# A 3x3 convolution on Trainium2: half of the tile rows of steps two and three computed as six row products, and every step of the schedule placed anew

## What was changed

The first convolution of steps two and three (s = 1 and 2) computes its second half (units 2 and 3, the rows near the middle of the image) by the same algorithm as the second convolution: VectorE spreads rows of `xs` into six planes, TensorE makes three units of products, ScalarE drains them, VectorE merges them into `t`, and ScalarE then adds the bias and takes the relu in place (rectify). Step one and the first halves stay direct. That is 16 of 48 halves. The weights for it, `sw`, are made on VectorE at the start. A half keeps its four gaps in the order: two units of two parts each before, three units and one empty gap where it is short. All steps of spread, merge, rectify and attention have places in new tables, given as a gap with a fraction that orders steps within the gap. The final relu of a pair also waits for the DMA that adds `dx`.

```diff
...
+SHORT = ({(1, 1), (2, 1)}, {(1, 1), (2, 1)}, {(1, 1), (2, 1)})
+
+
+def is_short(a, s, h):
+
+    return (s, h) in SHORT[table_of(a)]
+
+
@@ the order of units and the places of the steps @@
 GAPS = []
 for _it in range(ITERATIONS):
     _gap = 0
     for _nth, _phase in enumerate(phases(_it)):
         if _nth in (0, 3, 4):
-            for _b in range(BLOCKS):
-                GAPS += [(_it, _gap + 2 * _b + _sub, _phase and (*_phase, _b), _sub) for _sub in range(2)]
-            _gap += 2 * BLOCKS
+            for _h in range(HALVES):
+                if _phase and is_short(*_phase[1:], _h):
+                    _units = [((*_phase, short_part(_h, _u)), 1) for _u in range(PARTS)] + [(None, 0)]
+                else:
+                    _units = [(_phase and (*_phase, 2 * _h + _b), _sub) for _b in range(2) for _sub in range(2)]
+                GAPS += [(_it, _gap + _n, *_unit) for _n, _unit in enumerate(_units)]
+                _gap += len(_units)
...
+CONV_PLACES = (
...
+    {
+        (SPREAD, CONV0, 1, 1): 25.78, (SPREAD, CONV0, 2, 1): 21.11, (SPREAD, CONV1, 0, 0): 7.13,
+        (SPREAD, CONV1, 0, 1): 11.52, (SPREAD, CONV1, 1, 0): -2.62, (SPREAD, CONV1, 1, 1): 2.41,
+        (SPREAD, CONV1, 2, 0): 30.8, (SPREAD, CONV1, 2, 1): 31.1,
+        (MERGE, CONV0, 1, 1): 34.07, (MERGE, CONV0, 2, 1): 28.8, (MERGE, CONV1, 0, 0): 13.67,
+        (MERGE, CONV1, 0, 1): 17.8, (MERGE, CONV1, 1, 0): 8.27, (MERGE, CONV1, 1, 1): 12.19,
+        (MERGE, CONV1, 2, 0): 39.15, (MERGE, CONV1, 2, 1): 43.65,
+        (RECTIFY, CONV0, 1, 1): 40.72, (RECTIFY, CONV0, 2, 1): 28.2,
+    },
+    {
...
+def schedule():
+
+    found = []
+    for half in PRODUCTS:
+        conv, a, s, h = half
+        later, _nth = PHASE_OF[conv, s]
+        base = GAP_COUNT * (a + later)
+        conv_places = CONV_PLACES[table_of(a)]
+        found.append((base + conv_places[SPREAD, conv, s, h], a, (SPREAD, half)))
+        found.append((base + conv_places[MERGE, conv, s, h], a, (MERGE, half)))
+        if conv == CONV0:
+            found.append((base + conv_places[RECTIFY, conv, s, h], a, (RECTIFY, half)))
+    for a in range(PAIRS):
+        table, base = (FINAL, PAIRS) if a == PAIRS - 1 else (LAST, PAIRS) if a == PAIRS - 2 else (LATE, a + 2)
+        found += [(GAP_COUNT * base + at, a, step) for step, at in table.items()]
+    found.sort(key=lambda entry: entry[0])
+    at = {}
+    for place, a, step in found:
+        at.setdefault(max(-1, int(place // 1)), []).append((a, step))
+    return at
+
+
+TODO = schedule()
+
...
@@ ScalarE @@
+            def drain_products(unit):
                 n = NUMBER[unit]
-                h, part = unit[3] // PARTS, unit[3] % PARTS
-                half = HALVES * FIRST[unit[1:3]] + h
+                conv, part = unit[0], part_of(unit)
+                plane = PLANE[half_of(unit)]
+                factor = H_STEP if conv == CONV1 else 1.0
                 act.wait_ge(conv_ready, n + 1)
...
+                if conv == CONV1 and part == 0:
+                    nc.scalar.activation(to[:, 0], at[:, 0], ACT.Identity, bias=b2_third[:, :], scale=factor)
+                    nc.scalar.activation(to[:, 1], at[:, 1], ACT.Copy, scale=factor).then_inc(drained, 1)
                 else:
-                    nc.scalar.activation(to, at, ACT.Copy, scale=H_STEP).then_inc(drained, 1)
+                    nc.scalar.activation(to, at, ACT.Copy, scale=factor).then_inc(drained, 1)
+
+            def rectify(half):
+                h = half[3]
+                act.wait_ge(t_merged, RANK[half] + 1)
+                if h == 1:
+
+                    for side in range(2):
+                        here, there = slice(CH * side, CH * side + CH), slice(CH * (1 - side), CH * (1 - side) + CH)
+                        main = nc.scalar.activation(t[here, 8 * BLOCKS + 1, :, 1:COLS + 1],
+                                                    t[there, 8 * BLOCKS, :, 1:COLS + 1], ACT.Relu,
+                                                    bias=b1_col[there, :])
+                    main.then_inc(edge_copied, 1)
+                    act.wait_ge(edge_copied, EDGES.index(half) + 1)
+                rows = t[:, 16 * h + 1:16 * h + 17, :, 1:COLS + 1].rearrange("p j i w -> p (j i) w")
+                nc.scalar.activation(rows, rows, ACT.Relu, bias=b1_col[:, :]).then_inc(rectified, 1)
...
@@ VectorE @@
+            def transform_w1():
+                dve.wait_ge(w1_copied, 1)
+                rows = [w1_t[:, K * r:K * (r + 1), :].rearrange("p x o -> p (x o)") for r in range(K)]
+                for side in range(2):
+                    to = [sw[:, side, k, :, :].rearrange("p x o -> p (x o)") for k in range(6)]
+                    link(transform_rows(to, rows[1], [(slice(0, P), rows[2 * side], rows[2 - 2 * side])]))
+
...
+            def spread_t(half):
+
+                _conv, a, s, h = half
+                plane, at = PLANE[half], 16 * h
+                for needed in range(HALVES):
+                    source = (CONV0, a, s, needed)
+                    if source in RANK:
+                        dve.wait_ge(rectified, RANK[source] + 1)
+                    else:
+                        dve.wait_ge(drained, NUMBER[(CONV0, a, s, 2 * needed + (1 if h >= needed else 0))] + 1)
                 rows = t.rearrange("p s i w -> p s (i w)")
                 vec.tensor_tensor(q[:, :, :], rows[:, at + 2:at + 18, :], rows[:, at:at + 16, :], ALU.subtract
-                                  ).then_inc(t_read, 1)
+                                  ).then_inc(stepped, 1)
                 centre, ahead = (rows[:, at + k:at + k + 16, :].rearrange("p (c r) w -> p c r w", r=4)[:, :, 0:2, :]
                                  for k in (1, 3))
-                if combined:
-
-                    dve.wait_ge(dx_made, combined)
-                vec.scalar_tensor_tensor(eo[:, :, :, :], centre, -4.0, ahead, ALU.mult, ALU.add).then_inc(t_read, 1)
-                step = q.rearrange("p (c r) w -> p c r w", r=4)
-                if half >= V_RING:
-
-                    done = CONV1S[(half - V_RING) // HALVES] + (PARTS * ((half - V_RING) % HALVES) + PARTS - 1,)
-                    dve.wait_ge(conv_ready, NUMBER[done] + 1)
-                to = v[half % V_RING].rearrange("p c k i w -> p c k (i w)")
-                dve.wait_ge(t_read, 2 * half + 1)
+                vec.scalar_tensor_tensor(eo[:, :, :, :], centre, -4.0, ahead, ALU.mult, ALU.add).then_inc(stepped, 1)
+                to = v[plane % V_RING].rearrange("p c k i w -> p c k (i w)")
+                spread_planes(plane, to, q.rearrange("p (c r) w -> p c r w", r=4), eo)
+
+            def spread_x(half):
+
+                _conv, a, s, h = half
+                plane, tile = PLANE[half], xs[a % X_RING]
+                if s == 0:
+                    for c in range(CHUNKS - 1 + h):
+
+                        dve.wait_ge(x_loaded[a % X_RING][c], 64 * (a // X_RING + 1))
+                else:
+                    for part in range(HALVES):
+                        dve.wait_ge(x_added[part], 32 * (FIRST[a, s - 1] + 1))
+                top = [tile[:, 16 * h + k:16 * h + k + 16, :] for k in range(4)]
+                end = ROWS + 1 - 16 * h
+                bottom = [tile[:, end - k:end - k - 16:-1, :] for k in range(4)]
+                step = q.rearrange("p r w -> p (r w)").rearrange("p (s j w) -> p s j w", s=2, w=PADDED)
+                eo_rows = eo.rearrange("p c r w -> p (c r w)").rearrange("p (s c k w) -> p s c k w", s=2, c=TILES, k=2)
+                for side, rows in enumerate((top, bottom)):
+                    last = vec.tensor_tensor(step[:, side], rows[2], rows[0], ALU.subtract)
+                last.then_inc(stepped, 1)
+                for side, rows in enumerate((top, bottom)):
+                    fours = [part.rearrange("p (c r) w -> p c r w", r=4) for part in rows]
+                    for k in range(2):
+                        last = vec.scalar_tensor_tensor(eo_rows[:, side, :, k, :], fours[1][:, :, k, :], -4.0,
+                                                        fours[3][:, :, k, :], ALU.mult, ALU.add)
+                last.then_inc(stepped, 1)
+                to = v[plane % V_RING].rearrange("p c k i w -> p (c k i w)").rearrange(
+                    "p (c k w) -> p c k w", c=2 * TILES, k=6)
+                spread_planes(plane, to, step.rearrange("p s (c r) w -> p (s c) r w", r=4),
+                              eo_rows.rearrange("p s c k w -> p (s c) k w"))
+
+            def spread_planes(plane, to, step, ends):
+
+                if plane >= V_RING:
+
+                    dve.wait_ge(conv_ready, NUMBER[last_unit(PRODUCTS[plane - V_RING])] + 1)
+                dve.wait_ge(stepped, 2 * plane + 1)
                 vec.scalar_tensor_tensor(to[:, :, 2], step[:, :, 1], 2.0, step[:, :, 2], ALU.mult, ALU.add)
                 vec.scalar_tensor_tensor(to[:, :, 3], step[:, :, 1], -2.0, step[:, :, 2], ALU.mult, ALU.add)
```

(174 more changed lines are left out.)

117 lines of the change are left out of this document (64 added, 53 removed).

## The computation

```python
# x: (16, 64, 64, 64) float32; 64 channels, 64x64 pixels
for _ in range(3):                                   # first layer
    t = relu(conv3x3(x, w1) + b1)                    # "first convolution"
    x = x + (conv3x3(t, w2) + b2) / 3                # "second convolution"
x = relu(x)
# second layer, 8 heads of 8 channels, N = 64 * 64 pixels
q, k, v = split(qkv_w @ x)
k, v = layernorm(k) * kln_w + kln_b, layernorm(v) * vln_w + vln_b      # std with ddof=1, over 8 channels
kv = k^T v / N                                       # one 8x8 matrix per head and image
ret = q @ kv + x
out = gelu(o2_w @ gelu(o1_w @ ret) + x)
```

## Baseline

| what | value |
|---|---|
| median of 3 runs | 1433.42 us (1433.38 to 1433.68) |
| the profiled execution's own time | 1435.13 us |
| its span in the profile | 1433.4 us |
| mean granted TensorE clock | 0.972 |
| TensorE matmul busy (PE) | 1315.3 us, 92% |
| VectorE busy (DVE) | 863.7 us, 60% |
| ScalarE busy (ACT) | 556.2 us, 39% |
| GpSimd busy (POOL) | 91.1 us, 6% |
| first convolution, L785 | 6912 matmul records, 776.4 us busy |
| second convolution, L809 | 6912 matmul records, 394.9 us busy |
| chain that ended last | PE 75%, DVE 11%, ACT 5%, DMA 4%, issue 3% |

### Profiler output for the unedited kernel

How to read it: one execution, slowest core, us unless ns; L and a number is a source line. 1 busy time by engine, 2 the same in 40 slices (tenths; PEclk the granted TensorE clock), 3 DMA queues, 4 the chain that set the end, 5 groups by cost and what they waited for, 6 DMA issues and landing times.

```text
span 1433.4 us, 40106 instructions
## 1 busy us (share of the span) xinstructions
PE 1315.3 (92%) x18613; PEld 823.8 (57%) x18613; DVE 863.7 (60%) x1079; ACT 556.2 (39%) x610; POOL 91.1 (6%) x119
## 2 busy tenths in 40 slices
PE   7799999999999999999999999999999999988754
PEld 3446556576466665576566764666655665645341
DVE  1824744594566835596465945668355964665563
ACT  1212212462335523354244623365233542454364
POOL 2000100010000100001000100001000010010000
PEclk9999999999999999999999999999999999999787
DMA  8610510233070502705053330705027150340142
GB/s 121 114 29 1 98 26 17 47 63 62 16 153 13 112 13 51 130 18 108 3 114 65 63 62 16 151 15 112 13 50 130 21 104 5 86 93 2 32 91 59
DMA packets 88663, 88.93 MB, mean 62 GB/s; under 512 B 71856, under 2 KB 71856, under 8 KB 88496
## 3 DMA queue, kind: packets, MB, share of 16 engines
q0 software_dynamic: 13824, 51.91, 19.2%
q1 hardware_dynamic: 74512, 34.16, 12.4%
q10 hardware_dynamic: 160, 0.30, 0.1%
HBM read 17.66 MB, written 16.78 MB: 24 GB/s over the span
## 4 chain that ended last, share of the span: by engine, by line
PE 75%; DVE 11%; ACT 5%; DMA 4%; issue 3%; SPq 2%; POOL 0%; ACTq 0%; DVEq 0%
PE ps L785 49%; PE ps L809 16%; PE ps L841 3%; DMA xs<-in_x 2%; PE ps L882 2%; SPq L331 2%; PE ps L891 2%; PE ps L853 2%; DVE q L598 1%; ACT g L499 1%; DVE rstd L680 1%; DMA xs<-dx 1%; ACT kv L491 1%; DVE v L615 1%; DVE kv L685 1%
## 5 line engine op out<-in xcount | busy, mean ns | idle before, releaser
L785 PE MATMUL ps<-xs,w_t 64*64 64x512 f32 x6912 | 776.4, 595 | 18.7 <-DMA xs<-dx 8.1
L785 PEld LDWEIGHTS ps<-xs,w_t 64*64 64x64 f32 x6912 | 386.3, 134 | 359.8 <-issue 288.9
L809 PE MATMUL ps<-v,fw 64*64 64x256 f32 x6912 | 394.9, 379 | 11.8 <-ACT m L461 9.5
L809 PEld LDWEIGHTS ps<-v,fw 64*64 64x64 f32 x6912 | 300.9, 133 | 100.4 <-issue 16.4
L434 ACT ACTIVATE t<-ps,b_col 128x1024 f32<-128x1024 f32 x96 | 108.5, 1130 | 424.7 <-PE ps L785 424.5
L598 DVE TENSOR_TENSOR q<-t 128x2112 f32<-128x2112 f32 x48 | 113.0, 2355 | 106.6 <-ACT t L434 102.1
L410 POOL DMA_DIRECT2D xs<-dx x96 | 83.4, 968 | 1286.0 <-DVE dx L660 1276.2
L666 DVE TENSOR_REDUCE rstd<-g 128x128 f32<-128x1024 f32 x64 | 77.9, 1217 | 123.6 <-ACT g L499 123.6
L841 PE MATMUL ps<-kvw,y 64*64 64x128 f32 x2048 | 75.6, 283 | 31.9 <-ACT g L499 18.2
L491 ACT ACTIVATE kv<-ps 128x1024 f32<-128x1024 f32 x64 | 65.6, 1025 | 93.4 <-PE ps L841 90.2
L710 DVE TENSOR_TENSOR y<-ps,xs 128x1024 f32<-128x1024 f32 x32 | 39.0, 1223 | 99.6 <-PE ps L891 94.2
(11 more groups left out here) (89 smaller groups left out, 806.3 us busy)
## 6 DMA issues: line engine op xcount, KB each, us to landing
xs<-dx POOLq DMA_DIRECT2D x96, 528.0 KB, 6.1
xs<-in_x SPq DMA_DIRECT2D x128, 128.0 KB, 4.6
out<-y SPq DMA_DIRECT2D x64, 256.0 KB, 3.2
q<-in_L_conv_w ACTq DMA_DIRECT2D x2, 144.0 KB, 3.5
v<-in_L_conv_w SPq DMA_DIRECT2D x2, 144.0 KB, 3.1
b_col<-in_L_conv_b SPq DMA_DIRECT2D x4, 0.2 KB, 3.5
y<-in_L_conv_qkv_w SPq DMA_DIRECT2D x4, 16.0 KB
y<-in_L_conv_o_w SPq DMA_DIRECT2D x4, 16.0 KB
```

The lines of the kernel that those rows point to most:

```text
L785: last = mm(to[CH * side:CH * side + CH, BANK * p:BANK * p + BANK], w1_t[half, tap, :], tile[half, rows, c:c + COLS], start=tap == 0, stop ...
L809: last = mm(to[CH * i:CH * i + CH, at:at + SPAN], fw[rows, product, c, :], v[half % V_RING][rows, tiles, place, i, c:c + COLS], start=c == ...
```

## Timing with the edit

New time over old: 0.9604, so faster.

The changed kernel takes 1378.75 us (median of 4, 1375.42 to 1380.7) against 1433.55 us for the kernel before (median of 4, 1433.38 to 1435.9): ratio 0.9604, 95% interval 0.9581 to 0.9626. It is 54.8 us faster, where 85 us were forecast. The profiled execution took 1380.19 us with a span of 1378.2 us.

The account below looks back on a forecast made before the run. TensorE was taken to set the full iteration, with VectorE nearly level after the change. Seven iterations at 11 us and 8 us from the first gave 1433 - 77 - 8 = 1348 us, range 1312 to 1395.

Parts of the forecast that it names:

- TensorE loses 128 us of work: First convolution: sixteen halves go from direct, 16.1 us, to short, 8.1 us, taking 16 x 8.0 = 128 us off TensorE.
- A spread and a merge add 14.3 us to VectorE, 229 us in all: On VectorE, each short half adds a spread of 7.7 us and a merge of 6.6 us, 229 us in the kernel.
- A full iteration of the kernel before takes about 158 us: Mid-run: 864 first-convolution matmul records per pair of images, with 2516 in 460 us, give a full iteration of about 158 us.
- The 11 us of gain per iteration: Full iterations: each of seven was to get 11 us shorter, 77 us in all.
- 131 us for VectorE and 136 for TensorE: Work in a full iteration: VectorE rises from 102 to about 131 us, TensorE falls from about 152 to 136 us.
- The engines are then nearly level: Full iterations with two short halves: VectorE at about 131 us and TensorE at 136 us are nearly level.
- So a full iteration takes about 147 instead of 142 us, since each engine waits for the other: Full iterations: in-order queues wait for each other through spread, products, merge and rectify, so about 147 us, not 142.
- The new places of the attention steps are taken as neutral: Attention steps, moved in the static order: their new places were taken to change nothing, with no time counted.
- The first short half gives 8 us, the last pair nothing: The first iteration's single short half gains about 8 us; the last pair's 8 us are paid back by merge and rectify.

## Review

### Why the kernel is faster, and by less than forecast

**Main cause.** Sixteen halves of the first convolution cost TensorE 8.3 us each instead of 16.2 us, and TensorE set the full iterations of the kernel before: in one of 166.80 us it was busy 160.04 us and VectorE 106.70 (stretch, its us, then PE, PEld, DVE, ACT, POOL, granted clock, DMA share, GB/s):

```profile
583.50:750.30 166.80, 160.04 (x2328) 101.95 (x2329) 106.70 (x132) 69.26 (x76) 10.38 (x12) 1.00 0.34 65
```

With all steps at their new places but these halves direct, the kernel took 1489.96 us; with them short, 1378.75 us: the short halves are worth 111 us. The new places alone cost 54 us (1489.96 against 1435.74 us for the kernel before, measured beside it). The difference is 57 us, and the measured gain of the whole change is 55 us.

**What ate half of it.** In five iterations TensorE waits 10.4 to 11.65 us ahead of the first unit of a new pair, because the load of its rows is issued only after the last attention block of the pair that held the tile, and that block now has three product units behind it, where it had five. Behind each wait the clock was lower: the next 112 records took 14.60 to 15.26 us instead of 12.29. The sum is 5 x (10.9 + 2.7) = 68 us. With the load issued in parts, its first rows early, and no step moved, the kernel took 1318.72 us, 60 us less, with 5.6 us of waits for rows left; the kernel before took 1424.64 us with the same edit, 11 us less. With the load in parts in both kernels the change is worth 105.9 us.

Step by step:

- *TensorE loses 128 us of work.* Right: 16 x 7.9 = 126 us by the mean cost of a record in the two traces.
- *A spread and a merge add 14.3 us to VectorE, 229 us in all.* Right: 221 us measured.
- *A full iteration of the kernel before takes about 158 us.* Wrong: new pairs start 167.3 us apart in the kernel before ((917.97 - 583.46)/2). Matmul records were counted in a stretch that didn't hold whole iterations, and this stretch had more of the first convolution than the mean. The 11 us of gain per iteration didn't rest on it, but the shares of the engines did: 131 us for VectorE and 136 for TensorE were forecast. VectorE's 106.70 us of 166.80 and two short halves at 221/16 us each give about 134 us; with the load in parts 133.44 of 150.80 us were measured, and 146.53 for TensorE.
- *The engines are then nearly level.* By busy time less so than said, but VectorE had no room to spare: 80 us of added work on it made the kernel with the load in parts 89 us slower (1408.1 against 1318.72 us), 58 us of that as more idle time of TensorE and 25 us as work at a lower clock in the profiled executions.
- *So a full iteration takes about 147 instead of 142 us, since each engine waits for the other.* This is the step that failed. The reason named cost little: with the load in parts in both kernels an iteration is 151.3 instead of 165.4 us, so 14.1 of the 15.8 us of TensorE's saved work are gained and 1.7 are lost, not 5. The reason not named cost far more: with the load as it is, iterations are 163.6 us apart, 3.7 us less than before instead of the forecast 11. The 12.3 us between 151.3 and 163.6 are the wait and the lower clock behind it.
- *The new places of the attention steps are taken as neutral.* Failed, and it is the missing term. The tables show the last addition of a pair move from place 36 to 38.88 of 42; two of the five product units that hid the load, 5.5 us, now stand ahead of it.
- *The first short half gives 8 us, the last pair nothing.* The traces agree. TensorE's stretch of the first iteration that holds the first short half, between the same two landmarks, took 64.3 us before (71.36 to 135.66) and 55.9 after (70.77 to 126.63). Up to the first unit of pair 3, 38 us are gained with the load in parts in both kernels (415.15 against 377.24 us) by five short halves, 7.6 us each. From the start of the last full iteration to the end the kernel before takes 1433.4 - 1084.3 = 349 us and the one with the load in parts 1318.6 - 984.2 = 334 us: 15 us, what the two short halves of the full iteration give alone.

That the time lay in the range is in part luck: two errors went opposite ways. With the load in parts in both kernels the change gains 105.9 us, 21 more than the forecast 85, since each of seven full iterations gains about 14 us and not 11; the late load, for which nothing was taken off, takes 51 us of it away again.

**What stays open.** The load is later by 5.2 us against TensorE's work, and it also takes 15.1 instead of 11.0 us from its first issue to TensorE's start. The DMA engines are full in that time in both kernels (share 1.00 in the changed kernel, 1.08 in the kernel before), but the mix differs: the queue that GpSimd's additions of `dx` use took 38.5% of the 16 engines' time from 534.3 to 549.4 us in the changed kernel, and 14.5% from 572.4 to 583.5 us in the kernel before. The Trainium skill, "DMA: Bandwidth & Descriptors", section "Issuing engines are not separate DMA queues", says that transfers issued from different engines run on the same 16 DMA engines and interleave. These shares agree. No run took the additions away, so the 4.1 us are not shown to be theirs. No run has the new places with direct halves and the load in parts either, so it isn't shown that the new places cost nothing else.

### What to carry to other kernels

When steps are placed anew in a static order, look for the transfers that a moved step sets free, and measure the work that stands between that step and the first reader of the transfer: here 8 us of products in place of 13 us, beside a load whose first rows need 11 to 15 us, cost half of the gain. A wait that is removed by moving the step can come back under another engine's name when other work stands ahead of the step in that engine's queue; starting the transfer earlier, in the parts that are free already, left TensorE's other waits as they were. Count an iteration by its landmarks in the timeline, not by records in a stretch.

### What the runs showed that was not expected

- An engine busy 82% of the span had no room where it mattered: with the load in parts, 5.0 us more in each of 16 places on VectorE cost 89 us for 80 us of work, though it idles some 17 us in each iteration of 150.8 us, and still 17 us with the added work.
- Waits cost more than their own length: of the 83 us between the two profiled executions only 58 were idle time of TensorE, the other 25 the same matmuls at a mean granted clock of 0.941 instead of 0.964.
- A wait of 10.8 us costs TensorE about 13.7 us: clock 0.50 for another 5.9 us of work behind it. A wait of 4.43 us, with a second of 1.34 us behind it, also took the clock to 0.50 in the stretch from 520 to 530 us (with the last attention steps two places earlier), while the wait of 1.5 us in the kernel before left it at 1.00.
- SyncE issued the 16 transfers of a pair, 128 KB each, over 16.9 to 17.8 us, more than 1 us apart, so in what order they are issued decides when a first reader can start.
